# Expert results scattered to their places tile by tile and loaded in token order, in place of gathers after the tiles

## The diff under test

Each sorted row becomes 129 words wide; the last word is the number of the token's place in `token_out`, written by GpSimd ahead of the scatters (rows that no token fills hold numbers behind the results, from a constant copied in at the start). VectorE keeps this word of each tile, and once the tile's y is out of its bank GpSimd scatters it by that word to `token_out`. After the last tile SyncE loads `token_out` with 4 (m = 1: 8) plain DMAs of 256 KB. The weight copies leave GpSimd: VectorE copies the first product's weights and ScalarE the second's, two tiles ahead, and each reads the expert's column from a register load of its own. ScalarE's stores fall away.

```diff
                         pool.wait_ge(place_ready, a + 1)
                         after(pool, rows_scaled, a)
                     n = (3, 5)[a]
+                    if b == 1:
+                        number_rows(pool, own, xn_rows, 0)
                     for t in range(n * (b - 1), min(n * b, (a + 1) * TILES)):
+                        if t == TILES:
+                            pool.wait_ge(scattered, 16 * 2 * TILES)
+                            number_rows(pool, own, xn_rows, 1)
                         scatter(pool, a, t)
...
 
-            return 16 * 4 * (1, 3, 4)[m]
+            return 16 * (1, 3, 4)[m]
...
             def step(j, slot, turn):
-                sp.wait_ge(rows_T, first + j + 1)
+                sp.wait_ge(rows_evac, first + j + 2)
...
+            sp.wait_ge(rows_out, 16 * tile_no(m, J))
+            for q in range(4):
+                for k in range(2 if m == 1 else 1):
+                    back = (rows_back, xn)[k]
+                    at = k * TILES + 4 * q
+                    sp.dma_start(back[:, 4 * q:4 * q + 4, :],
+                                 token_out[at * P:(at + 4) * P, :].rearrange("(t p) c -> p t c", p=P)
+                                 ).then_inc(gathered[q], 16)
...
-                pe.wait_ge(w_ready, first + j + 1)
+                pe.wait_ge(w_up_ready, first + j + 1)
...
             def down(j, slot):
+                pe.wait_ge(w_down_ready, first + j + 1)
                 pe.wait_ge(tile_h, first + j + 2)
...
 
-            def rows_out_of_bank(j, s):
+            def up_weights(j, slot):
+                at = dve.value_load(tile_col[0:1, bass.ds(j, 1)], min_val=0, max_val=(MOE[m]["n"] - 1) * W)
+                if not (isinstance(j, int) and j < 4):
+                    dve.wait_ge(tile_down, first + j - 2)
+                g.tensor_copy(B["w"][:, slot, 0:up_width], weights[:, bass.ds(at, up_width)]).then_inc(w_up_ready, 1)
+
+            def rows_out_of_bank(j, slot):
+                s = slot % 2
                 dve.wait_ge(rows_T, first + j + 1)
+                g.tensor_copy(row_no[:, bass.ds(j, 1)], B["rows"][:, slot, P:P + 1].bitcast(I32))
...
 
             def step(j, slot, turn):
                 if not (isinstance(j, int) and j == J - 1):
-                    rows_out_of_bank(j + 1, (slot + 1) % 2)
+                    rows_out_of_bank(j + 1, (slot + 1) % 4)
+                if m != 1 and not (isinstance(j, int) and j < 3):
+                    y_out_of_bank(j - 3, (slot + 1) % 4)
+                if not (isinstance(j, int) and j > J - 3):
+                    up_weights(j + 2, (slot + 2) % 4)
                 if m == 1:
                     gated(j, slot)
-                elif not (isinstance(j, int) and j < 3):
-                    y_out_of_bank(j - 3, (slot + 1) % 4)
 
             dve.wait_ge(tiles_ready, m + 1)
+            up_weights(0, 0)
+            up_weights(1, 1)
             rows_out_of_bank(0, 0)
-            over_tiles(dve, m, step, lead=3)
+            over_tiles(dve, m, step, lead=3, tail=2)
             if m != 1:
...
-            def store(j):
-                act.wait_ge(tile_y, first + j + 2)
-                nc.scalar.dma_start(sorted_out[bass.ds(j * P, P), :], B["y"][:, bass.ds(j, 1), :].rearrange("p t n -> p (t n)")
-                                    ).then_inc(rows_out, 16)
+            W, down_at = SORTED[m]["width"], SORTED[m]["down"]
+            weights = col(MOE[m]["region"], MOE[m]["plan"], "w12")
+
+            def down_weights(j, slot):
+                at = act.value_load(tile_col[0:1, bass.ds(j, 1)], min_val=0, max_val=(M["n"] - 1) * W)
+                if not (isinstance(j, int) and j < 4):
+                    act.wait_ge(tile_down, first + j - 2)
+                nc.scalar.activation(B["w"][:, slot, down_at:W], weights[:, bass.ds(at + down_at, W - down_at)],
+                                     ACT.Copy).then_inc(w_down_ready, 1)
...
             def step(j, slot, turn):
                 hidden(j, slot)
-                if not (isinstance(j, int) and j < 4):
-                    store(j - 4)
+                if not (isinstance(j, int) and j > J - 3):
+                    down_weights(j + 2, (slot + 2) % 4)
...
+                if not (isinstance(j, int) and j > J - 3):
+                    down_weights(j + 2, (slot + 2) % 4)
+
+            act.wait_ge(tiles_ready, m + 1)
+            down_weights(0, 0)
+            down_weights(1, 1)
             if m == 1:
...
                     gated_y(j, j % 4)
-                    store(j)
             else:
...
-                    store(j)
+                over_tiles(act, m, step, lead=4, tail=2)
...
+        def number_rows(pool, own, rows, k):
+
+            own.inc(nc.gpsimd.tensor_copy(rows[:, :, P:P + 1].bitcast(I32),
+                                          col(common, COMMON, "number", k * TILES, TILES).unsqueeze(2).bitcast(I32)))
+            own.wait(pool)
+
         def scatter(pool, m, t):
 
-            source = y if m == 2 else xn
+            source = y_rows if m == 2 else xn_rows
             k, t0 = divmod(t, TILES)
-            nc.gpsimd.indirect_dma_start(sorted_in, bass.IndirectOffsetOnAxis(place[:, t:t + 1], 0), source[:, t0, :],
+            nc.gpsimd.indirect_dma_start(sorted_in[m], bass.IndirectOffsetOnAxis(place[:, t:t + 1], 0), source[:, t0, :],
...
-        def sorted_pool(pool, m):
-            M = MOE[m]
-            J, first, W = sorted_tiles(m), tile_no(m, 0), SORTED[m]["width"]
-            weights = col(M["region"], M["plan"], "w12")
-            pool.wait_ge(tiles_ready, m + 1)
+        def sorted_pool(pool, own, m):
+            J, first = sorted_tiles(m), tile_no(m, 0)
             if m == 2:
+                number_rows(pool, own, y_rows, 0)
                 pool.wait_ge(place_ready, m + 1)
                 for t in range(TILES):
                     scatter(pool, m, t)
             for j in range(J):
-                at = pool.value_load(tile_col[0:1, j:j + 1], min_val=0, max_val=(M["n"] - 1) * W)
-                if j > 3:
-                    pool.wait_ge(tile_down, first + j - 2)
-                nc.gpsimd.tensor_copy(TILE[m]["w"][:, j % 4, :], weights[:, bass.ds(at, W)]).then_inc(w_ready, 1)
-            pool.wait_ge(rows_out, 16 * tile_no(m, J))
-            for t in range(TILES):
-                for k in range(2 if m == 1 else 1):
-                    back = (rows_back, xn)[k]
-                    nc.gpsimd.indirect_dma_start(back[:, t, :], None, sorted_out[0:J * P, :],
-                                                 bass.IndirectOffsetOnAxis(place[:, k * TILES + t:k * TILES + t + 1], 0)
-                                                 ).then_inc(gathered[t // 4], 16)
+                pool.wait_ge(tile_y, first + j + 2)
+                nc.gpsimd.indirect_dma_start(token_out, bass.IndirectOffsetOnAxis(row_no[:, j:j + 1], 0),
+                                             TILE[m]["y"][:, j, :], None).then_inc(rows_out, 16)
...
-            sp.wait_ge(zeroed, 1)
-            for a in range(0, sorted_tiles(1), TILES):
-                n = min(TILES, sorted_tiles(1) - a)
-                sp.dma_start(sorted_in[a * P:(a + n) * P, :].rearrange("(t p) c -> p t c", p=P), z[:, 0:n, :]
-                             ).then_inc(cleared, 16)
+            for m in range(3):
+                sp.dma_start(sorted_in[m], packs["unused_rows"][0:sorted_tiles(m) * P, :]).then_inc(cleared[m], 16)
...
```

More of the change, by code:

```diff
@@ L33 @@
 L0E, L0F, L1E, L1F, L2E, L2K, L3E, L3F = 14, 256, 8, 256, 16, 32, 8, 512
-COMMON, COMMON_W = plan_pack([("ident", P), ("ones", P), ("tie", 16), ("slot_no", 40), ("slot_of_row", 1)])
+COMMON, COMMON_W = plan_pack([("ident", P), ("ones", P), ("tie", 16), ("slot_no", 40), ("slot_of_row", 1),
+                               ("number", 2 * TILES)])
 PACK0, PACK0_W = plan_pack([("wqkv", 384), ("bqk", 256), ("bv", 1), ("wo", P), ("bo", P), ("router", L0E),
@@ L53, in sorted_tiles, with build @@
     return TILES * choices + experts - 1
-def build(nc, packs, x_in, out, sorted_in, sorted_out, stop=99):
+def build(nc, packs, x_in, out, sorted_in, token_out, stop=99):
     with ExitStack() as ctx:
@@ L77, in build @@
         x = sb("x", [P, TILES, P])
-        xn = sb("xn", [P, TILES, P])
+        xn_rows = sb("xn", [P, TILES, P + 1])
+        xn = xn_rows[:, :, 0:P]
         xT = sb("xT", [P, BATCH * SEQ])
@@ L89, in build @@
         work = sb("work", [P, 11008])
-        y = work[:, 0:TILES * P].rearrange("p (t c) -> p t c", t=TILES)
+        y_rows = work[:, 0:TILES * (P + 1)].rearrange("p (t c) -> p t c", t=TILES)
+        y = y_rows[:, :, 0:P]
         def col(region, plan, name, a=0, n=None):
@@ L102, in build @@
         stored = sem("stored")
-        zeroed = sem("zeroed")
-        cleared = sem("cleared")
+        cleared = [sem(f"cleared{m}") for m in range(3)]
         choice_ready = sem("choice_ready")
@@ L118, in build @@
         rows_evac = sem("rows_evac")
-        w_ready = sem("w_ready")
+        w_up_ready = sem("w_up_ready")
```

(64 more changed lines are left out.)

## What the kernel has to compute

```python
# layer 0: 14 experts, one for each token
idx = argmax(x @ router); w = softmax(x @ router)[idx]
moe = (gelu(x @ w1[idx] + b1[idx]) @ w2[idx] + b2[idx]) * w
# layer 1: 8 experts, two for each token
vals, ids = top_k(xn @ router.T, 2); w = softmax(vals)
u, gate = split(xn @ w_up[ids].T); out = sum(((u * silu(gate)) @ w_down[ids].T) * w) + skip
# layer 3: 8 experts, one for each token
x = x + gelu(xf @ w1[idx]) @ w2[idx]
```

## The kernel as it stood

| | |
|---|---|
| median of three runs | 1173.96 us (1173.76 to 1175.07) |
| profiled execution | 1174.41 us, span 1172.6 us |
| busy in the span | PE 78%, DVE 62%, ACT 51%, POOL 37% |

### Profiler output for the unedited kernel

The page is one execution under the profiler, slowest core; times in us unless marked ns, Lnnn a source line. Parts: engine busy times, 40 slices in busy tenths (PEclk is TensorE's granted clock), DMA queues, the critical chain, the costliest instruction groups (busy, mean ns, idle before and its releaser), DMA issues. The chain is left out here.

```text
span 1172.6 us, 26885 instructions
## 1 busy us (share of the span) xinstructions
PE 915.6 (78%) x9844; PEld 668.0 (57%) x9850; DVE 731.9 (62%) x1715; ACT 593.6 (51%) x984; POOL 430.4 (37%) x631
## 2 busy tenths in 40 slices
PE   3499997944799989903898889769999999971690
PEld 2356655833687759901477677546665655541680
DVE  4589883355788844414645644678999999952120
ACT  1178885512477753301134344438888888860220
POOL 1346621541776614563011000034443344203545
PEclk9589998955899989956899999979999999995795
DMA  9100001340000002215000000000000000000212
GB/s 353 56 15 15 11 2 29 105 159 23 14 25 25 19 15 74 81 51 191 2 0 1 1 0 0 1 1 2 2 2 2 2 1 2 2 1 22 60 58 72
DMA packets 39048, 43.96 MB, mean 37 GB/s; under 512 B 5152, under 2 KB 35616, under 8 KB 38432
## 3 DMA queue, kind: packets, MB, share of 16 engines
q1 hardware_dynamic: 21744, 28.17, 6.9%
q0 software_dynamic: 4096, 8.40, 2.3%
q10 hardware_dynamic: 13104, 5.97, 1.7%
HBM read 28.76 MB, written 13.76 MB: 36 GB/s over the span
## 5 line engine op out<-in xcount | busy, mean ns | idle before, releaser
L903 ACT ACTIVATE work<-ring 128x1024 f32<-128x1024 f32 (+1 forms) x256 | 249.3, 974 | 72.5 <-PE ring L640 50.7
L799 DVE TENSOR_REDUCE mrow<-ring 128x4 f32<-128x1024 f32 x192 | 233.7, 1219 | 32.5 <-PE ring L603 32.4
L673 PE MATMUL bank<-work,Vaug 128*32 128x256 f32 (+1 forms) x2048 | 132.2, 371 | 1.6 <-DVE work L820 1.2
L509 POOL CAST Z<-work 128x512 bf16<-128x512 f32 (+1 forms) x122 | 81.6, 669 | 110.1 <-DVE work L475 84.1
L296 PE MATMUL bank<-maskb,identb 128*128 128x512 bf16 x127 | 37.2, 452 | 84.7 <-DVEq L303 82.1
L1254 PE MATMUL ring<-work 128*128 128x128 f32 x612 | 90.0, 289 | 1.0 <-DVE work L1290 0.4
L1410 POOL COPY work<-region_b 128x768 f32 (+1 forms) x62 | 56.1, 910 | 79.8 <-PE ring L1263 48.9
L585 PE MATMUL ring<-identb,Z 128*128 128x128 bf16 x1024 | 74.3, 231 | 13.1 <-DVE Z L506 12.8
L1254 PEld LDWEIGHTS ring<-work 128*128 128x128 f32 x612 | 80.9, 203 | 2.8 <-POOL work L1410 0.9
L892 ACT ACTIVATE work<-bank 128x512 bf16<-128x512 bf16 x128 | 76.5, 597 | 11.5 <-PE bank L627 11.5
L673 PEld LDWEIGHTS bank<-work,Vaug 128*32 128x32 f32 x2048 | 64.0, 109 | 31.8 <-issue 3.8
(11 more groups left out here) (325 smaller groups left out, 2029.4 us busy)
## 6 DMA issues: line engine op xcount, KB each, us to landing
work<-sorted_in SPq DMA_DIRECT2D x91, 64.0 KB, 1.9
sorted_out<-work ACTq DMA_DIRECT2D x91, 64.0 KB, 1.6
region_b<-in_pack SPq DMA_DIRECT2D x1, 4747.5 KB, 14.3
region_a<-in_pack SPq DMA_DIRECT2D x1, 4242.0 KB, 13.2
region_a<-in_pack SPq DMA_DIRECT2D x1, 3598.0 KB, 14.3
region_b<-in_pack SPq DMA_DIRECT2D x1, 3332.5 KB, 23.1
sorted_in<-z SPq DMA_DIRECT2D x2, 1024.0 KB, 19.0
out<-x SPq DMA_DIRECT2D x1, 1024.0 KB, 5.8
```

What stands on the lines that cost most here:

```text
L509: return g.tensor_copy(dst, src.unsqueeze(2).to_broadcast([P, R, count, HD]))
L673: ins = nc.tensor.matmul(bank6[32 * j:32 * j + 32, g * SEQ + from_q:(g + 1) * SEQ], Vaug[:, b % 2, t, 32 * head:32 * head + 32], PT[:, PT_ ...
L799: g.tensor_reduce(mrow[:, p, :], ring[:, s:s + 2, :].rearrange("p h (t n) -> p (h t) n", t=2), AX_X, ALU.max).then_inc(red_done, 1)
L903: g.activation(PT[:, PT_SLOT[p], :].rearrange("p (h n) -> p h n", h=2)[:, :, 0:width], ring[:, s:s + 2, 0:width], ACT.Exp, scale=SC).then_ ...
```

## On the chip

Change in run time: -3.6%.

The changed kernel took 1132.8 us (median), the kernel before 1173.86; the ratio is 0.9642 with a 95% interval of 0.9614 to 0.9669. The profiled execution took 1131.54 us, its span is 1129.6. One of the four runs of the changed kernel took 1158.58 us, at a mean granted clock of 0.888 in place of 0.908, and the ratio leaves it out; no trace of it was kept.

The account below looks back on a forecast made before the run. The prediction took TensorE to bound the tile loops and GpSimd's row of gathers the stretches behind them. Gains of 15 + 26 + 7 less 8 lost gave 40 us, so 1134 us, between 1115 and 1152.

Parts of the forecast that it names:

- The tails: Behind the tile loops, gains as indirect DMAs move into the loops: 15 us (m=2), 26 (m=1), at most 7.5 (m=0).
- GpSimd fits beneath the tiles: In the loops, indirect DMAs of about 1.25 us fit beneath tiles of 1.65 (m=1), 2.1 (m=2), barely 1.3 (m=0).
- The loss at m = 0: In the m=0 loop, ScalarE's activations, copy and read take about 1.4 us a tile, losing some 5 us.
- The 3 us lost at m = 1: In the m=1 loop, weight copies and register reads on VectorE and ScalarE fit closely, losing 3 us.
- The way to a slower kernel: In the loops, copies and reads, or slowed scatters, stretch each of 91 tiles over 0.55 us: 1180 us, chance 0.05.
- The sum: Whole kernel: gains of 15 + 26 + 7 less 8 lost make 40 us, some 1134 us.

## Review

### Why the prediction was right, and where it was not

**The main cause.** The time fell from 1173.86 to 1132.8 us because GpSimd's indirect DMAs, one after the other at about 1.26 us, left the place behind the tile loops, where but for the bias product of m = 0 no other engine had work, and now run beneath TensorE's products. The stretches behind the three loops shrank by 8.7, 27.2 and 14.5 us. With the new scatters and plain loads kept, but every scatter held back until the last tile was done, these stretches were 102.8 us longer than in the changed kernel and the whole took 1260.36 us. So it is the place of the indirect DMAs that counts, not that loads replaced gathers.

**The tails (15 at m = 2, 26 at m = 1, at most 7.5 at m = 0): right, but for a bound at m = 0.** The prediction had one scatter, its landing and four loads behind the last y of m = 2, about 9 us; the trace has 9.5 from the last y (1112.62) to the last landing (1122.14). Scatter and landing took 3.24 us of it in place of 3.65, as the landing of 2.22 us already holds the scatter's own 0.95, and the loads 6.26 in place of some 5. The Trainium skill, in "DMA: Bandwidth & Descriptors", section "Anatomy of one DMA — SWDGE (gpsimd) path", puts a DMA issued by GpSimd at about 2.0 us and its bytes at 436 GB/s, an estimate of 2.15 us for a tile's 64 KB; the trace agrees, with 2.22. At m = 1 VectorE was to wait 12 us in place of 38.1, and it waits 11.0. At m = 0 the wait of 7.5 us fell to 0, since the loads land beneath the bias product. The stretch gave 8.7 us, more than the bound, because the bias product's 32 matmuls took 4.73 us in place of 5.77 (mean granted clock of their stretch 0.79 in place of 0.64); nothing in the prediction stood for that.

**GpSimd fits beneath the tiles: right, but only because the weight copies left it.** With the copies put back on GpSimd beside the scatters, it needed 2.0 us for a tile of m = 1, with gaps of some 0.2 us, the three loops grew by 11.0, 18.2 and 5.0 us, and the kernel took 1165.03 us. That the scatters would only just fit at m = 0 held too: a tile took 1.39 us there, and when VectorE's register read was left out there and a tile took 1.12 us, less than the 1.26 of a scatter, the last scatter began 9.2 us behind the last y.

**The loss at m = 0: near in size by luck, wrong in its engine.** The prediction lost about 5 us there to ScalarE, with two activations, a copy and a read that were to take 1.4 us a tile. (Against the 1.3 us that it gave a tile before, its own figures make 3 us for 29 tiles and not 5.) The loop lost 6.5, and VectorE lost them: with ScalarE's work unchanged, but VectorE copying from a fixed column without the register read, the loop fell from 40.2 to 32.6 us. VectorE stood still 13.5 us ahead of its 29 copies, and this fell to 0.2. ScalarE did all of its work there in 1.12 us a tile, so its 1.4 us was too much: its two activations, for one, overlap, and take 0.62 us together and not twice 365 ns. The step that failed is that ScalarE sets the pace of m = 0; what set it was VectorE's register read, for which the prediction had no time of its own.

**The 3 us lost at m = 1: too much; the loop lost 0.6.** The reason why it is so little was not in the sum at all. The prediction gave no worth to ScalarE's stores of y, which the change also removes. With the weight copies moved and the stores left on ScalarE the loop of m = 1 took 83.2 us; with the stores moved to SyncE as well it took 60.6, where the changed kernel has 61.7. The room for the weight copies on ScalarE is the room that the stores left, some 22 us in that loop.

**The way to a slower kernel** was copies and reads, or scatters slowed by VectorE's copies, that stretch every tile by over 0.55 us. By the prediction's own terms, 48 us gained and 50 lost, that way ends at 1176 and not at 1180. The first is real: the weights moved alone, with stores and gathers kept, did stretch the tiles of m = 1 by 0.57 us. In the changed kernel, without the stores, the 91 tiles lost 7.3 us, 0.08 each. The second is small: a scatter of m = 1 took 992 ns (mean) beside VectorE's copies, and 957 when it stood behind the loop. The Trainium skill, in "SBUF — State Buffer", section "SBUF: two separate sides", says that GpSimd can't write DMA descriptors while VectorE makes an fp32 copy within SBUF. The trace agrees: scatters that began while a weight copy had 0.26 us or more still to run took 1.09 to 1.13 us, those with 0.15 or 0.16 left 0.98, and those with at most 0.08 left 0.95. On the mean that is 35 ns a scatter. A tile takes 1.58 us and a scatter about 1.26, and GpSimd stood still 57.2 us waiting for y, so it cost nothing here.

**The sum.** 50.4 us gained behind the loops and 7.3 lost in them are 43 in the profiled executions, 41 between the medians; the prediction had 48 and 8. The gains are near for the reason given; that the losses are near too is luck, as the loss at m = 0 came from another engine and the one at m = 1 hardly came.

### What to carry to other kernels

Where nothing else is left to run, a row of indirect DMAs behind a loop costs its issue time in full, here some 20 us for the 16 gathers of m = 2. If the destination can be carried with the data, each piece can be sent to its place as it is done, and the rest read back by plain loads. Making room on one engine moves work to others: count, for each engine, the DMA issues and register reads a step beside its busy time, and count as a gain what the change takes off it. A part that loses when it is made alone, as the weight copies did, can be what the whole needs, so ask of each part what it makes room for.

### What the runs showed of the hardware that was not expected

At m = 0 a register read on VectorE, with the address worked out from it, cost more than the copy that it served: about 0.5 us of standing still a tile (13.5 us at 26 of the 29 copies) ahead of copies of 299 ns.

TensorE's granted clock in layer 2's first products, 40 to 80 us behind the last add of m = 1, differed between kernels, though none of the edits touches them. The views of windows, first of the changed kernel and then of the kernel whose scatters all stood behind the loop (length, busy us of PE, PEld, DVE, ACT and POOL, clock, DMA):

```profile
557.50:597.50 40.00, 39.38 (x194) 31.20 (x192) 18.03 (x31) 18.42 (x42) 3.23 (x5) 0.96 0.00 0
```

```profile
635.10:675.10 40.00, 40.00 (x117) 27.60 (x117) 14.38 (x20) 4.50 (x12) 4.03 (x7) 0.50 0.00 0
```

At 0.50, which is 1.2 GHz in place of 2.4, TensorE was busy without a gap and did 117 products where the other did 194; the stretch to m = 2 was 26.3 us longer. With the weights moved alone it was the same, 24.1 us longer than before. The stretch holds one loop of products on TensorE. In the kernel with the scatters behind the tile loop the clock stood at 1.00 just ahead of this loop (618.0 to 623.8) and fell to 0.50 with its first products; all of it ran so, from 623.86 to 677.7, four of its products in 3.76 us. In the changed kernel it ran from 546.17 to 574.3, the same four in 1.96 us, which is 26 us less. TensorE had stood still for 2.37 us ahead of it in both, and the clock rose again only after other products had followed. From the last product of m = 1 to its last add 65.0 us had passed in the one kernel, and 46.7 in the one with the weights moved alone; in the kernel before 46.2 had passed too, and its stretch was not longer. So the length of neither pause decides it alone. What does was not settled, and the readings above therefore go by stages and not by whole times.
